# Windowed attention and gated experts, one core: keys loaded ahead of the residual, gate steps moved behind the first logits

### What is the reference?

```python
h = layernorm(x, 1e-6)
q, k, v = windows(roll(h, -3) @ w_qkv.T)            # 12 heads, 49 tokens a window
attn = softmax(q @ k.T * 32**-0.5 + pos_bias + mask)
x = x + roll((attn @ v) @ w_out.T + b_out, 3)
t = layernorm(x, 1e-5)
probs = softmax(t @ gate_w + gate_b)                # 4 experts, the best 2 kept, renormalised
y = [gelu(t @ w1[e] + b1[e]) @ w2[e] + b2[e] for e in range(4)]
out = x + sum(masked[..., e] * y[e] for e in range(4))
```

### Which lines change?

Four orders change; no operation is added or dropped. On SyncE the key transfers go ahead of the residual load. On TensorE and ScalarE the third values and their copy go ahead of the gate's, and the order in which the two front banks are taken follows. On VectorE the tile statistics of the second norm go ahead of the first output copy, and their aggregation and centring ahead of the third probabilities. The gate steps go behind the first logits and the last output copy.

```diff
--- before.py
+++ after.py
@@ -67,7 +67,7 @@
 VALUES = [f"v{n}" for n in range(PAIRS)]
 UPS = [f"up{n}" for n in range(UP)]
 PREP = ["T1", "k0", "k1", "k2", "q0", "v0", "q1", "q2", "v1", "v2", "v3"]
-FRONT = ["y", "T1", "k0", "k1", "k2", "q0", "v0", "q1", "q2", "T2", "v1", "gate", "v2", "v3"]
+FRONT = ["y", "T1", "k0", "k1", "k2", "q0", "v0", "q1", "q2", "T2", "v1", "v2", "gate", "v3"]
 TAIL = UPS
 FRONT_LAST = ["y", "T2", "gate"]
 FIRST_TURN = -2
@@ -332,10 +332,10 @@
                     sp.wait_ge(xhat_done, d + 4)
                     move(pieces(x_in, *rows(x, d + 4)), x_loaded, True)
                 if valid(d + 3):
+                    copied(sp, Uses(d), "k2")
+                    spread_keys()
                     sp.wait_ge(xb_done, d + 3)
                     move(pieces(xr, *rows(x, d + 3)), xr_loaded, True)
-                    copied(sp, Uses(d), "k2")
-                    spread_keys()
                 if valid(d):
                     sp.wait_ge(acc_done, (d + 1) * E)
                     move(pieces(acc, *rows(out, d)), stored, False)
@@ -575,6 +575,7 @@
                     attend(made, d + 2, 2)
                 if prepared:
                     values(u, 1)
+                    values(u, 2)
                 if up:
                     gate_scores(u)
                 down(3)
@@ -582,7 +583,6 @@
                     turn_probs(made, d + 2, 3)
                 if prepared:
                     scores(u, d + 3, 0)
-                    values(u, 2)
                 if attended:
                     attend(made, d + 2, 3)
                 if prepared:
@@ -740,13 +740,13 @@
                     tT_copy(u)
                 if prepared:
                     values_copy(u, 1, d + 3)
+                    values_copy(u, 2, d + 3)
                 if up:
                     gate_exponentials(u, d + 1)
                 down(3)
                 if attended:
                     probT_copy(d + 2, 3)
                 if prepared:
-                    values_copy(u, 2, d + 3)
                     values_copy(u, 3, d + 3)
                 if up:
                     gelus(u, range(UP))
@@ -758,13 +758,19 @@
 
         @block.vector
         def _(dve):
-            def norm_stats(src, st, mv, stats, aggregated, s):
+            def tile_stats(src, st, stats):
                 for t in range(TILES):
                     nc.vector.bn_stats(st[:, t, :], src[:, t, :]).then_inc(stats, 1)
+
+            def aggregate(st, mv, stats, aggregated, s):
                 dve.wait_ge(stats, (s + 1) * TILES)
                 nc.vector.tensor_copy(scratch[:, :], st[:, TILES - 1, 0:1])
                 for t in range(TILES):
                     nc.vector.bn_aggr(mv[:, t, :], st[:, t, :]).then_inc(aggregated, 1)
+
+            def norm_stats(src, st, mv, stats, aggregated, s):
+                tile_stats(src, st, stats)
+                aggregate(st, mv, stats, aggregated, s)
 
             def centre(dst, src, mv, aggregated, centred, s):
 
@@ -972,12 +978,15 @@
                     probabilities(d + 2, 1)
                 if attended:
                     logits(d + 2, 3)
+                if up:
+                    tile_stats(x1, st2, stats2)
+                if attended:
                     outputs_copy(d + 2, 0)
+                if up:
+                    aggregate(st2, mv2, stats2, mean2, d + 1)
+                    centre(that, x1, mv2, mean2, centred2, d + 1)
+                if attended:
                     probabilities(d + 2, 2)
-                if up:
-                    norm_stats(x1, st2, mv2, stats2, mean2, d + 1)
-                    centre(that, x1, mv2, mean2, centred2, d + 1)
-                if attended:
                     outputs_copy(d + 2, 1)
                 if up:
                     normalise(that, rs2, rstd2, centred2, that_done, d + 1)
@@ -993,11 +1002,12 @@
                     outputs_copy(d + 2, 2)
                 if up:
                     gate_logits(u, d + 1)
+                if prepared:
+                    logits(d + 3, 0)
+                if attended:
+                    outputs_copy(d + 2, 3)
+                if up:
                     gate_weights(d + 1)
-                if prepared:
-                    logits(d + 3, 0)
-                if attended:
-                    outputs_copy(d + 2, 3)
                 if valid(d + 4):
                     normalise(xhat, rs1, rstd1, centred1, xhat_done, d + 4)
                 if prepared:
```

More of the change, by code:

```diff
@@ L974, in turn @@
                     logits(d + 2, 3)
+                if up:
+                    tile_stats(x1, st2, stats2)
+                if attended:
                     outputs_copy(d + 2, 0)
-                    probabilities(d + 2, 2)
                 if up:
-                    norm_stats(x1, st2, mv2, stats2, mean2, d + 1)
+                    aggregate(st2, mv2, stats2, mean2, d + 1)
                     centre(that, x1, mv2, mean2, centred2, d + 1)
                 if attended:
+                    probabilities(d + 2, 2)
                     outputs_copy(d + 2, 1)
@@ L995, in turn @@
                     gate_logits(u, d + 1)
-                    gate_weights(d + 1)
                 if prepared:
@@ L1000, in turn @@
                     outputs_copy(d + 2, 3)
+                if up:
+                    gate_weights(d + 1)
                 if valid(d + 4):
```

### What did one profiled run look like?

The page is one execution under the profiler, slowest core; times in us unless marked ns, Lnnn a source line. Parts: engine busy times, 40 slices in busy tenths (PEclk is TensorE's granted clock), DMA queues, the critical chain, the costliest instruction groups (busy, mean ns, idle before and its releaser), DMA issues.

```text
span 4830.0 us, 169748 instructions
## 1 busy us (share of the span) xinstructions
PE 4438.0 (92%) x65156; PEld 3461.2 (72%) x65156; DVE 3920.0 (81%) x9383; ACT 3023.5 (63%) x6016; POOL 2351.3 (49%) x2444
## 2 busy tenths in 40 slices
PE   6999999999999999999999999999999999999998
PEld 4777777777777777777777777777777777777776
DVE  7888888888888888888888888888888888888884
ACT  4666666666666666666666666666666666666664
POOL 2544554455445544554455445544554455445544
PEclk9999999999999999999999999999999999999999
DMA  1111111111111111111111111111111111111110
GB/s 45 32 28 27 26 32 28 27 26 31 28 27 26 31 29 27 26 31 29 27 26 30 30 27 26 30 30 27 26 30 30 27 26 29 31 27 26 29 31 13
DMA packets 233689, 137.70 MB, mean 29 GB/s; under 512 B 183516, under 2 KB 233564, under 8 KB 233661
## 3 DMA queue, kind: packets, MB, share of 16 engines
q1 hardware_dynamic: 230760, 135.70, 11.6%
q10 hardware_dynamic: 2900, 1.61, 0.1%
HBM read 40.85 MB, written 19.27 MB: 12 GB/s over the span
## 4 chain that ended last, share of the span: by engine, by line
PE 44%; DVE 39%; issue 10%; POOL 5%; ACT 1%; DVEq 1%; DMA 0%; SPq 0%; POOLq 0%
PE mm L378 15%; PE mm L488 11%; PE ps_s L420 6%; PE mm L457 6%; DVE prob L817 5%; DVE rowsum L813 4%; DVE st L763 3%; DVE that L780 3%; POOL rs L1016 3%; DVE above L883 3%; DVE prob L796 3%; PE mm L447 2%; DVE oT L828 2%; PE mm L431 2%; DVE rowmax L803 2%
## 5 line engine op out<-in xcount | busy, mean ns | idle before, releaser
L1025 POOL TENSOR_TENSOR biased<-yb,b2s 128x384 f32<-128x384 f32 x512 | 627.0, 1225 | 1525.6 <-ACT yb L632 1525.6
L488 PE MATMUL mm<-w2s,hT 128*64 128x96 f32 x21504 | 1132.7, 247 | 3.4 <-ACT yb L632 3.4
L488 PEld LDWEIGHTS mm<-w2s,hT 128*64 128x64 f32 x21504 | 1063.8, 137 | 12.9 <-issue 4.5
L690 ACT ACTIVATE hT<-mm,drop 128x392 f32<-128x392 f32 x1536 | 794.1, 587 | 250.8 <-PE mm L378 249.0
L420 PE MATMUL ps_s<-kd,q 128*64 128x196 f32 x6144 | 638.6, 336 | 130.9 <-DMA kd<-k 84.3
L632 ACT ACTIVATE vd<-mm 64x384 f32<-64x384 f32 x1024 | 496.8, 485 | 383.7 <-PE mm L405 377.6
L420 PEld LDWEIGHTS ps_s<-kd,q 128*64 128x64 f32 x6144 | 421.0, 135 | 287.5 <-issue 150.7
L378 PE MATMUL mm<-tT_high,w_high 97*128 97x392 f16 x1536 | 510.4, 332 | 103.8 <-DVE oT L830 103.2
L1035 POOL TENSOR_TENSOR acc<-acc,weighted 128x384 f32<-128x384 f32 x512 | 562.6, 1099 | 40.1
L632 ACT ACTIVATE yb<-mm 128x384 f32<-128x384 f32 x512 | 251.6, 491 | 523.1 <-PE mm L488 520.1
L796 DVE SCALAR_TENSOR_TENSOR prob<-ps_s,score_scale,bias 128x392 f32<-128x392 f32 (+1 forms) x1024 | 486.8, 517 | 95.7 <-PE ps_s L420 69.2
(11 more groups left out here) (126 smaller groups left out, 7905.4 us busy)
## 6 DMA issues: line engine op xcount, KB each, us to landing
kd<-k SPq DMA_DIRECT2D x512, 147.0 KB, 2.9
x_in<-in_x SPq DMA_DIRECT2D x384, 42.0 KB
xr<-in_x SPq DMA_DIRECT2D x384, 42.0 KB
out<-acc SPq DMA_DIRECT2D x384, 42.0 KB
x_in<-in_x SPq DMA_DIRECT2D x128, 21.0 KB
xr<-in_x SPq DMA_DIRECT2D x128, 21.0 KB
out<-acc SPq DMA_DIRECT2D x128, 21.0 KB
w1s<-in_w ACTq DMA_DIRECT2D x1, 576.0 KB
```

Of the source, the lines that this page charges most:

```text
L488: ins = nc.tensor.matmul(ps_h[SLOT * odd:SLOT * odd + SLOT, t * C:(t + 1) * C], hT[:, e * EC + j, at:at + SLOT], w2s[:, e * EC + j, :], st ...
L690: done(u, f"up{n}", nc.scalar.activation(hT[:, n, 0:T], ps[:, 0:T], ACT.Gelu, scale=drop[:, 1:2]))
L1025: nc.gpsimd.tensor_tensor(biased[:, :, :], yb[e % 2][:, :, :], b2s[:, e:e + 1, :].broadcast_to([128, TILES, C]), ALU.add).then_inc(biased_ ...
```

### How long did it take before?

| quantity | value |
|---|---|
| median of 3 runs | 4828.05 us |
| profiled execution, its own time | 4831.83 us |
| its span | 4830.0 us |
| PE busy | 4438.0 us (92%) |
| DVE busy | 3920.0 us (81%) |
| ACT busy | 3023.5 us (63%) |
| POOL busy | 2351.3 us (49%) |
| granted TensorE clock, of full speed | 0.996 |
| one turn, first output product to the next one (2002.19 to 2039.36) | 37.17 us |
| gate steps in it, L877 to L892 (2025.24 to 2030.25) | 5.01 us |
| their 128x64 operations L880, L881, L882, L883 | 1.00, 0.21, 0.75, 1.04 us |
| VectorE wait ahead of the first output copy, L828 | 1.02 us |

### What was predicted before the run?

The prediction took the third scores, which need VectorE's second logits to have read PSUM, as the deciding step. About 0.4 us saved a turn over 127 turns, about 50 us, gave 4778 us, range 4725 to 4842 us.

### Faster or slower?

Slower: a run takes 0.88% more time than it did.

The changed kernel takes 4871.16 us (median of 4 runs, 4868.78 to 4871.83) against 4828.77 us of the kernel before, a ratio of 1.0088 with a 95% interval of 1.0071 to 1.0106. The forecast was 4778 us. The changed kernel has six more lines ahead of VectorE's logits, so L796 of before is L802 here, and the gate steps are L883 to L898.

What follows compares the result with a forecast made beforehand.

Steps and rivals of the forecast that it cites:

- The key wait of 0.64 us goes: TensorE's first batch of scores waits 0.64 us for the keys; with key transfers ahead of the residual load, this goes.
- The third values and the split statistics cancel: Ahead of the first scores: 0.6 us of TensorE work added, low half of token transpose 0.5 us earlier; scores end near 2027.25.
- The gate steps take 2.85 to 3.2 us: VectorE, between first and second logits: gate steps shrink from 5.01 us, since GpSimd is idle in most of that place.
- The third scores start 0.3 to 0.5 us earlier in the turn: TensorE, after the second logits' PSUM read: start near 2035.1 to 2035.3 instead of 2035.62; about 0.4 us a turn stays.
- The terms of the forecast (2027.25 + 4.34 + 3.0 + 0.4): Third scores' start: first scores' end, first logits to second logits' read without gate steps, gate steps, hand-over and GpSimd collisions.
- TensorE gives its lead back in one new wait there: Ahead of the third scores: TensorE arrives about 2 us early and gives nearly all back in one new wait.
- The way to slower: Gate steps keep 5.01 us in the new place, third scores start 1.4 us late each turn, about 5005 us; slower 0.18.

### Why was the prediction wrong?

The changed kernel takes 4871.16 us, 42 us more than before, where 50 us less was forecast. **The main cause is TensorE's clock.** The change gathers TensorE's short waits into one of 1.66 us a turn, ahead of the third scores. Behind it the granted clock falls to half in part of the turns: of three turns in a row, two took 36.97 and 36.93 us at full clock and one took 38.57 us at 0.96. In the whole trace 47 of 127 turns are such slow ones, and they cost 76 us together. With eight unused matmuls put into that wait the mean granted clock rose from 0.982 to 0.998 and the kernel took 4793.4 us, 77.7 us less than the changed one, although it does more. Against the kernel before, 4830.0 us beside it, that is a gain of 36.6 us: but for the clock the change would have gone the way that was forecast. The place of the third values lengthens that wait, since their work no longer lies between the first and the third scores: with them and their copy alone put back it was 1.17 us, the clock stayed at 0.998, and the kernel took 4648.5 us.

Point by point:

- *The key wait of 0.64 us goes.* It did; no wait for the keys is left.
- *The third values and the split statistics cancel, so the first scores end 0.6 us earlier.* This step failed. The low half of the token transpose came 0.6 us earlier (19.70 instead of 20.30 us into the turn), as forecast, but the third values did not just fill the time won. In the new bank order the gate product takes the bank of the second values and waits 0.54 us for ScalarE's copy of them, about 1 us long, which cannot start before their product is done. The first scores start 24.29 us into the turn, only 0.15 us earlier than before (24.44). With the third values and their copy alone put back the first scores start at 23.14 us, so that their place costs 1.15 us and not nothing.
- *The gate steps take 2.85 to 3.2 us instead of 5.01 us in the new place.* Right: 3.05 us. Their operations on 128x64 elements no longer run beside GpSimd, and one with two inputs in SBUF went from 1.04 to 0.22 us. The Trainium skill, "GPSIMD Engine Reference", section "1. Specifications", says that GpSimd shares its SBUF interfaces with VectorE and that VectorE's instructions with two SBUF inputs contend with it; this trace agrees, with these two durations.
- *The third scores start 0.3 to 0.5 us earlier in the turn, and 0.4 us a turn stays.* Near, for the turns at full clock: 33.19 instead of 33.43 us, which is 0.24 us, and a turn of 36.93 us instead of 37.17 us. Over 127 turns that is 30 us. The terms of the forecast (2027.25 + 4.34 + 3.0 + 0.4) add up to 2035.0, 0.6 us early, and not to the 2035.1 to 2035.3 that it states. From the end of the first scores to the start of the third ones they make 7.74 us, and 7.68 us were measured (2040.82 to 2048.50), so this path was as forecast. The rest is the start of the first scores, 0.45 us later than forecast.
- *TensorE gives its lead back in one new wait there.* True: a lead of about 2 us, nearly all of it given back, was forecast, and the wait is 1.66 us. **What failed is the price put on that wait: none.** The waits of TensorE that ended on other engines added up to 2.7 us a turn before, none above 0.9 us, and to 2.5 us after, with one of 1.66 us. That was taken as neutral, as if TensorE came out of one long wait at the same clock as out of several short ones. A turn behind which the clock fell was longer by 1.64 us (38.57 - 36.93). From the full-clock turn the kernel would take 4830 - 127 x 0.24, about 4800 us, by this estimate; the other 71 us lie near the 76 us that the 47 slow turns of the trace add, and near the 77.7 us that filling the wait gave back.
- *The way to slower: the gate steps keep 5.01 us, 5005 us.* It did not happen. The sign turned by a path that the forecast did not name.

The Trainium skill, "TensorE: Matmul & The Clock Gate", section "Part 1: The HAM clock gate (the "warmup" mystery)", says that the array runs at one of two clocks, 1.2 GHz after idling and 2.4 GHz when busy. This trace agrees in the levels: behind the wait of 1.66 us matmuls of 392 columns start 0.33 us apart in the slow stretch and 0.16 us apart behind it, in a kernel whose TensorE is busy for 92% of the span.

The parts of the change do not add up, as four kernels with the keys and the statistics as changed show (us, and the mean granted clock of the profiled execution):

| | gate steps ahead of the first logits | gate steps behind them |
|---|---|---|
| third values behind the first scores | 4809.2 (0.984) | 4648.5 (0.998) |
| third values ahead of the gate | 4674.8 (0.998) | 4871.2 (0.982) |

Either move alone makes the kernel faster, by 161 and 134 us; together they make it slower by 62 us. In the kernel with neither move, the gate steps stand ahead of the first logits and run beside GpSimd, and TensorE waits 1.07 us for the second scores and 0.86 us for an output bank. Moving them behind the logits lets these start at once, but from then on the third scores hang on the end of the first ones, with all of VectorE's work between. The early third values delay just these first scores, by 1.15 us. With both moves TensorE's wait is at its longest. Part of what either move alone brings is that the clock no longer falls: the kernel with neither has 38 turns of 127 with low clock, which add 61 us. Moving the gate steps alone, with none of the rest, gave 4811.9 us at a clock of 0.997, with a wait of 1.0 to 1.3 us at the same place. The keys and the statistics thus bring 163 us once the gate steps stand behind the logits (4811.9 to 4648.5), but 21 us where they do not (4829.7 to 4809.2). What stays open is what exactly decides in which turns the clock falls: the runs show it behind a single wait of 1.66 us, and in the kernel with both moves undone, which has waits of 1.07 and 0.86 us some 2 us apart, but not behind a single one of 1.17 us.

### What carries over to other kernels?

Waits of TensorE do not simply add up: when a change gathers short waits into a long one, read the mean granted clock and the length of single turns, and price the turns in which the clock falls. To test for it, put unused matmuls into the wait; if the kernel gets faster and the granted clock rises, as here, the clock is what the wait cost. When two moves each help alone, look for the event on which both hang before making them together.

### What did the runs show of the hardware?

- Added work made the kernel faster: eight matmuls a turn, 1.49 us of TensorE's timeline, for 77.7 us less in all.
- The clock fell in mid-kernel although TensorE was busy for 34.4 of 36.9 us in each full-clock turn. The 40 slices of the page show none of it; the mean of the span does (0.982, against 0.998 with the wait filled), and so does the length of single turns (38.57 against 36.93 us).
- VectorE's operations with two SBUF inputs on 128x64 elements take 0.22 us alone and 0.74 to 1.04 us beside GpSimd, so a chain of gate steps took 3.05 us in one place and 5.01 us in another.
